# Attention layer on TensorE: a new order of units over two sets of PSUM banks

### Which function is being tuned?

```python
def _L0_conv_ref(x, w_qkv, w_out, b_out):
    qkv = jnp.einsum('bhwc,cf->bhwf', x, w_qkv)
    qkv = qkv.reshape(B, n, 3, HEADS, DIM_HEAD)
    q, k, v = (qkv[:, :, i].transpose(0, 2, 3, 1) for i in range(3))
    q = jax.nn.softmax(q, axis=-2) * SCALE      # over the 32 channels of a head
    k = jax.nn.softmax(k, axis=-1)              # over the 1024 points
    context = jnp.einsum('bhdn,bhen->bhde', k, v)
    out = jnp.einsum('bhde,bhdn->bhen', context, q)
    out = out.transpose(0, 3, 1, 2).reshape(B, H, W, HIDDEN)
    return jnp.einsum('bhwc,cd->bhwd', out, w_out) + b_out
...
x = x + _L0_conv_ref(_gn(x), L0_conv_w_qkv, L0_conv_w_out, L0_conv_b_out)
x = x + _L1_conv_ref(_gn(x), L1_conv_W, L1_conv_b)
```

### What does the change do?

In layer 0 the units are placed anew on the two sets. The first half of the keys goes to `second`, so that both halves can stand at the same time; the turned keys go to `first`; the first half of the values goes to `second`. The second half of the queries no longer waits for the first values, but for the first half's shift alone. ScalarE and VectorE get a new order that follows from this. The sums and their adding to `x` are made by halves; in the last group they go to banks 0 and 1. Both halves of the queries are normalised on GpSimd, where it was one on each of GpSimd and VectorE. The bias comes in one transfer with a semaphore of its own that TensorE doesn't wait for, layer 1's seven tables are loaded during layer 0, and the `keep_warm` counts are 3 at the start, 3 more at the end of layer 0 and 1 at the start of layer 1, where they were 5, 0 and 8.

```diff
-        LOADS = 16 * (3 + Q)
+        LOADS = 16 * 3
...
-            for q in range(Q):
-                sp.dma_start(bo[quadrant(q), :], b_out).then_inc(s["w_loaded"], 16)
+            sp.dma_start(bo[:], b_out).then_inc(s["b_loaded"], 16)
+            for tile, table in const["later"]:
+                sp.dma_start(tile, table).then_inc(const["later_loaded"], 16)
...
-            for g in range(G):
-                pool.wait_ge(s["q_rec"], 2 * g + 1)
-                pool.wait_ge(s["q_exp"], 2 * g + 1)
-                nc.gpsimd.tensor_tensor(qs[:, 0], qs[:, 0], qrec[:, 0].unsqueeze(2).broadcast_to([P, Q * 4 * HEADS, DH]),
+            for n in range(2 * G):
+                half = n % 2
+                pool.wait_ge(s["q_rec"], n + 1)
+                pool.wait_ge(s["q_exp"], n + 1)
+                nc.gpsimd.tensor_tensor(qs[:, half], qs[:, half],
+                                        qrec[:, half].unsqueeze(2).broadcast_to([P, Q * 4 * HEADS, DH]),
                                         ALU.mult).then_inc(s["q_normed"], 1)
...
             def keys(g, half):
                 pe.wait_ge(s["xn_ready"], g + 1)
-                if half == 1:
-                    pe.wait_ge(s["k_max"], 2 * g + 1)
-                elif g > 0:
-                    pe.wait_ge(s["v_copied"], 2 * g)
+                if g > 0:
+                    pe.wait_ge(s["v_copied"], 2 * g - 1 + half)
+                if half == 0 and g > 1:
+                    pe.wait_ge(s["y_added"], 2 * (g - 1))
                 for q in range(Q):
-                    mm = pe.matmul(psum[:, q, :], w3[quadrant(q), HID:2 * HID],
+                    mm = pe.matmul(psum[:, Q * (1 - half) + q, :], w3[quadrant(q), HID:2 * HID],
                                    xn[quadrant(q), g % 2, half * BANK:(half + 1) * BANK], start=True, stop=True)
                 mm.then_inc(s["k_done"], 1)
@@ -162,20 +165,26 @@
                 if half == 0:
                     pe.wait_ge(s["k_max"], 2 * g + 2)
                 else:
-                    pe.wait_ge(s["v_copied"], 2 * g + 1)
+                    pe.wait_ge(s["q_shifted"], 2 * g + 1)
                 points(g, half, 0, lambda q: w3[quadrant(q), 0:HID]).then_inc(s["q_done"], 1)
             def values(g, half):
-                pe.wait_ge(s["q_shifted"], 2 * g + half + 1)
-                pe.wait_ge(s["wv_copied"], 1)
-                points(g, half, 0, lambda q: wv[quadrant(q)].rearrange("p h c -> p (h c)")).then_inc(s["v_done"], 1)
+                if half == 1:
+                    pe.wait_ge(s["t_exp"], 2 * g + 2)
+                elif g > 0:
+                    pe.wait_ge(s["gw_scaled"], g)
+                else:
+                    pe.wait_ge(s["wv_copied"], 1)
+                    pe.wait_ge(s["row_copied"], 1)
+                points(g, half, Q * (1 - half), lambda q: wv[quadrant(q)].rearrange("p h c -> p (h c)"))\
+                    .then_inc(s["v_done"], 1)
             def row(g):
                 pe.wait_ge(s["k_neg"], g + 1)
                 if g > 0:
-                    pe.wait_ge(s["qt_copied"], 2 * Q * g)
+                    pe.wait_ge(s["qt_copied"], 2 * Q * (g - 1) + Q)
                 pe.matmul(psum[:, Q, 0:P], kz[:].rearrange("p q c -> p (q c)"), const["ident"][:], start=True, stop=True)\
                   .then_inc(s["row_done"], 1)
@@ -184,12 +193,11 @@
                 if half == 1:
                     pe.wait_ge(s["t_exp"], 2 * g + 1)
                 else:
+                    pe.wait_ge(s["q_shifted"], 2 * g + 2)
                     pe.wait_ge(s["row_copied"], g + 1)
-                    if g > 0:
-                        pe.wait_ge(s["y_added"], g)
-                points(g, half, Q, lambda q: w3[quadrant(q), HID:2 * HID], more=True)
+                points(g, half, 0, lambda q: w3[quadrant(q), HID:2 * HID], more=True)
                 for q in range(Q):
-                    mm = pe.matmul(psum[:, Q + q, :].rearrange("p (j k) -> p j k", k=HID), ones[quadrant(q), :],
+                    mm = pe.matmul(psum[:, q, :].rearrange("p (j k) -> p j k", k=HID), ones[quadrant(q), :],
                                    krow[quadrant(q), :].unsqueeze(1).broadcast_to([C, 4, HID]), start=False, stop=True)
                 mm.then_inc(s["t_done"], 1)
@@ -197,6 +205,8 @@
                 pe.wait_ge(s["t_exp"], 2 * g + 2)
                 pe.wait_ge(s["v_copied"], 2 * g + 2)
+                if g + 1 < G:
+                    pe.wait_ge(s["qt_copied"], 2 * Q * g + 2 * Q)
                 for q in range(Q):
                     for n in range(NCH):
                         half, j = divmod(n, 4)
@@ -208,63 +218,66 @@
             def turn_queries(g, half):
                 pe.wait_ge(s["q_normed"], 2 * g + half + 1)
-                if half == 0:
-                    pe.wait_ge(s["t_exp"], 2 * g + 2)
+                if half == 0 and g + 1 < G:
+                    pe.wait_ge(s["k_max"], 2 * g + 3)
+                if half == 0 and g + 1 == G:
+                    pe.wait_ge(s["y_added"], 2 * g)
                 for q in range(Q):
-                    if half == 0 and q == Q - 1:
-                        pe.wait_ge(s["gw_scaled"], g + 1)
                     if half == 1:
                         pe.wait_ge(s["qt_copied"], 2 * Q * g + q + 1)
+                    if half == 1 and q == Q - 1 and g + 1 < G:
+                        pe.wait_ge(s["row_copied"], g + 2)
+                    if half == 0 and q == Q - 1 and g + 1 == G:
+                        pe.wait_ge(s["gw_scaled"], G)
                     for j in range(4):
                         mm = pe.transpose(psum[:, Q + (q + 1) % Q, j * P:(j + 1) * P],
                                           qs[:, half, HEADS * (4 * q + j):HEADS * (4 * q + j + 1), :], const["ident"][:])
                     mm.then_inc(s["qt_done"], 1)
-            def sums(g):
+            def sums(g, half):
                 pe.wait_ge(s["gw_scaled"], g + 1)
-                pe.wait_ge(s["qt_copied"], 2 * Q * (g + 1))
-                for half in range(NH):
-                    for q in range(Q):
-                        mm = pe.matmul(psum[quadrant(q), Q + 1 + half, :], gw[:, q, :], qt[:, q, half * BANK:(half + 1) * BANK],
-                                       start=True, stop=True)
+                if g + 1 < G:
+                    pe.wait_ge(s["v_copied"], 2 * (g + 1) + 1)
+                pe.wait_ge(s["qt_copied"], 2 * Q * g + Q * (half + 1))
+                for q in range(Q):
+                    mm = pe.matmul(psum[quadrant(q), (Q + 1 if g + 1 < G else 0) + half, :], gw[:, q, :],
+                                   qt[:, q, half * BANK:(half + 1) * BANK], start=True, stop=True)
                 mm.then_inc(s["y_done"], 1)
             pe.wait_ge(const["loaded"], const["count"])
-            keep_warm(pe, psum[:, 0, :], const, 5)
+            keep_warm(pe, psum[:, 0, :], const, 3)
             pe.wait_ge(s["w_loaded"], LOADS)
             for h in range(HEADS):
                 mm = pe.matmul(psum[:, Q + h, 0:C], wvt[C * h:C * h + C, :], wo[C * h:C * h + C, :], start=True, stop=True)
             mm.then_inc(s["wv_done"], 1)
             pe.wait_ge(s["set"], 3)
             pe.wait_ge(s["wv_copied"], 1)
-            keys(0, 0)
-            keys(0, 1)
-            queries(0, 0)
-            row(0)
-            turned_keys(0, 0)
-            values(0, 0)
-            turned_keys(0, 1)
-            queries(0, 1)
-            values(0, 1)
-            for g in range(1, G):
+            for g in range(G):
                 keys(g, 0)
-                context(g - 1)
                 keys(g, 1)
-                turn_queries(g - 1, 0)
+                if g > 0:
+                    turn_queries(g - 1, 0)
                 queries(g, 0)
-                turn_queries(g - 1, 1)
-                sums(g - 1)
+                row(g)
+                if g > 0:
+                    turn_queries(g - 1, 1)
+                queries(g, 1)
+                if g > 0:
+                    context(g - 1)
+                turned_keys(g, 0)
                 values(g, 0)
-                row(g)
-                queries(g, 1)
-                turned_keys(g, 0)
+                turned_keys(g, 1)
+                if g > 0:
+                    sums(g - 1, 0)
+                    sums(g - 1, 1)
                 values(g, 1)
-                turned_keys(g, 1)
             context(G - 1)
             turn_queries(G - 1, 0)
             turn_queries(G - 1, 1)
-            sums(G - 1)
+            sums(G - 1, 0)
+            sums(G - 1, 1)
+            keep_warm(pe, psum[:, 7, :], const, 3)
...
             act.wait_ge(s["wv_done"], 1)
             act.copy(wv[:], psum[:, Q:2 * Q, 0:C]).then_inc(s["wv_copied"], 1)
-            copy_row(0)
-            exp_keys(0, 0)
-            exp_queries(0, 0)
-            copy_values(0, 0)
-            exp_keys(0, 1)
-            exp_queries(0, 1)
-            copy_values(0, 1)
-            for g in range(1, G):
-                copy_queries(g - 1, 0)
```

(145 more changed lines are left out.)

### What did one profiled run look like?

How to read it: one execution, slowest core, us unless ns; L and a number is a source line. 1 busy time by engine, 2 the same in 40 slices (tenths; PEclk the granted TensorE clock), 3 DMA queues, 4 the chain that set the end, 5 groups by cost and what they waited for, 6 DMA issues and landing times. The chain is left out here.

```text
span 902.7 us, 18458 instructions
## 1 busy us (share of the span) xinstructions
PE 706.7 (78%) x8126; PEld 315.8 (35%) x8126; DVE 596.0 (66%) x507; ACT 384.4 (43%) x407; POOL 260.0 (29%) x147
## 2 busy tenths in 40 slices
PE   5576665796568989988998655799987996994976
PEld 3454444663111212212221233344446325431332
DVE  3676875453589988989898743463334264559885
ACT  0433544031377878878887121412111220497000
POOL 1201101123787787787776420100000000000000
PEclk8687898898889999999999987799999887997989
DMA  3000000149788898899885333000002122000112
GB/s 111 1 3 3 1 3 2 46 121 254 203 225 220 208 230 219 212 223 224 209 204 133 65 39 52 29 0 0 1 0 54 40 70 116 1 0 0 47 46 93
DMA packets 42618, 83.68 MB, mean 93 GB/s; under 512 B 23083, under 2 KB 26630, under 8 KB 42191
## 3 DMA queue, kind: packets, MB, share of 16 engines
q1 hardware_dynamic: 40050, 76.58, 33.8%
q0 software_dynamic: 2112, 4.98, 1.9%
q10 hardware_dynamic: 384, 1.05, 0.6%
HBM read 66.07 MB, written 12.32 MB: 87 GB/s over the span
## 5 line engine op out<-in xcount | busy, mean ns | idle before, releaser
L651 POOL TENSOR_SCALAR l_ramp<-l_ramp 128x1024 f32<-128x1024 f32 x64 | 178.9, 2797 | 64.1 <-ACT l_ramp L809 64.0
L906 DVE SCALAR_TENSOR_TENSOR l_prod<-l_ramp,psum 128x2048 f32<-128x2048 f32 x64 | 146.3, 2286 | 26.1 <-PE psum L735 14.5
L1093 PE MATMUL psum<-l2a_context,l2a_tz 128*128 128x496 f32 (+3 forms) x240 | 101.8, 587 | 14.8 <-DVE l2a_tz L1034 14.8
L735 PE MATMUL psum<-l_ramp,l_xs 32*32 32x512 f32 x2048 | 75.4, 611 | 32.3 <-DVE l_prod L906 27.1
L822 ACT ACTIVATE l_ramp<-l_ramp,l_shift 128x1536 f32<-128x1536 f32 x64 | 100.3, 1568 | 0.0
L898 DVE TENSOR_SCALAR l_ramp<-psum 128x1024 f32<-128x1024 f32 x64 | 78.0, 1219 | 8.9 <-PE psum L706 8.9
L809 ACT ACTIVATE l_ramp<-psum 128x1024 f32<-128x1024 f32 x64 | 65.6, 1025 | 36.9 <-PE psum L714 36.9
L1093 PEld LDWEIGHTS psum<-l2a_context,l2a_tz 128*128 128x128 f32 x240 | 46.5, 194 | 69.5 <-issue 54.6
L746 PE MATMUL psum<-l_prod,l_rsum 128*32 128x512 f32 x512 | 67.8, 606 | 1.5 <-DVE l_prod L906 1.5
L1515 POOL MEMSET l_half_one<- 128x1 f32 x1 | 0.1, 100 | 186.6 <-POOLq L973 186.6
L43 PE MATMUL psum<-c_ident 128*128 128x128 f32 x288 | 42.8, 321 | 11.1 <-PEq L60 4.8
(11 more groups left out here) (231 smaller groups left out, 1113.9 us busy)
## 6 DMA issues: line engine op xcount, KB each, us to landing
l_ramp<-l_rows SPq DMA_DIRECT2D x256, 192.0 KB, 4.2
l_c<-l_terms SPq DMA_DIRECT2D x8, 480.0 KB, 7.3
l_terms<-l_split SPq DMA_DIRECT2D x16, 192.0 KB, 5.1
x<-in_x_dram SPq DMA_DIRECT2D x4, 512.0 KB, 6.5
l_images<-l_ramp POOLq DMA_DIRECT2D x16, 128.0 KB, 3.8
l_rows<-l_prod SPq DMA_DIRECT2D x16, 128.0 KB, 6.5
l_xw<-l_images POOLq DMA_DIRECT2D x4, 512.0 KB, 4.9
l_xr<-x SPq DMA_DIRECT2D x16, 128.0 KB, 2.8
```

Of the source, the lines that this page charges most:

```text
L651: nc.gpsimd.tensor_scalar(both, both, 1.0, None, ALU.min).then_inc(s["clipped_singles"], 1)
L735: mm = pe.matmul(sums_ps[C * j:C * j + C, i, :], xs[C * i:C * i + C, g % 2, q, Q * sel + j, :], ramp1[C * i:C * i + C, n % (AHEAD + 1), j, ...
L906: dve.scalar_tensor_tensor(prod[:, n // Q % 2, n % Q].rearrange("p i n -> p (i n)"), ramp0[:, n % RING, :], 1.0, sums_ps.rearrange("p i n ...
L1093: mm = pe.matmul(out[:, :, lo:hi], tz[:, cg, ROWS[l] + reach + d, :, :], context[:, l % 2, cg, :, lo + d:hi + d], start=(d == 0), stop=(d ...
```

### How long did it take before?

| what | value |
|---|---|
| median of 3 runs | 909.21 us (907.49 to 909.67) |
| the profiled execution, its own time | 904.53 us |
| its span | 902.7 us |
| PE, DVE, ACT, POOL busy over the span | 706.7, 596.0, 384.4, 260.0 us |
| layer 0, up to its last instruction on GpSimd | about 167.2 us |
| 44.7 to 80 us: PE, DVE, ACT busy of 35.3 us | 24.31, 25.34, 13.69 us |
| 80 to 115 us: PE, DVE, ACT busy of 35.0 us | 23.23, 25.43, 15.47 us |
| granted TensorE clock, 0 to 44.7, 44.7 to 80, 80 to 115, 115 to 152 us | 0.76, 0.79, 0.84, 0.91 |

### What was predicted before the run?

Layer 0 was taken as set by a chain between TensorE and VectorE. Opening 3, three periods 16, layer 1's start 8.5 and tail 1 gave about 28 us off, 1 us lost later: 882 us, range 873 to 893.

### Faster or slower?

New time over old: 0.9595, so faster.

The changed kernel took 873.52 us (median of 4, 865.21 to 875.76) beside 909.07 us before (median of 4, 907.49 to 909.67): a ratio of 0.9595, interval 0.9531 to 0.9659. Timed again in a later comparison it took 873.97 us (6 runs) beside 903.35 us (17 runs), a ratio of 0.9648, interval 0.9592 to 0.9705. So it is faster, by 29 to 36 us as the medians have it. Medians are of all runs; the ratios leave out those over 1.5% above the fastest run of the same kernel.

A forecast was written before the change was run, and what follows sets the result against it.

The forecast's parts named there:

- the opening: Layer 0's start: TensorE stood until 13.20 for the bias; about 4 us come off, some given back, 3 in the sum.
- the start of layer 1: With one round of identity products and the tables loaded in layer 0, the convolutions start some 8.5 us sooner.
- the sum of the terms: Whole kernel: 3 + 16 + 8.5 and 1 for the tail, about 28 us off.
- 1 us lost again: Whole kernel: of the about 28 us off, 1 us is allowed to be lost later.
- The waits between the engines: Layer 0's later groups: most of VectorE's 6.4 us idle per group goes; period 29 to 30 us in place of 35.
- a gap before the second queries: Layer 0's groups: a cost set against the gains in the period, with no size of its own.
- a chain behind the second shift: Layer 0's groups: turned keys, exponential and copies, a cost set against the gains, with no size of its own.
- the tail: A term of 1 us off in the sum, beside some 16 us over three periods of layer 0.
- The pass moved to GpSimd: Layer 0's later groups: one pass of 2.3 us moves from VectorE to GpSimd, counted within the period.
- The way in which it could have been slower: Whole kernel: the outcome slower than before, given a chance of 0.03.

### Why was the prediction right in direction and wrong in its time?

I forecast 882 us, with a range of 873 to 893. Measured were 873.52 us as a median and, by the ratio of the runs, 872.2 us (0.9595 x 909.07), just under the range. I forecast 27 us less than before; the medians differ by 35.6 us.

**The main cause.** Layer 0 became shorter because the units of TensorE were placed anew on the two bank sets and half of the normalisation went to GpSimd. With these alone (the sums by halves among them), the opening and the start of layer 1 left as before, layer 0 ended at 150.6 us in place of 167.2 and the kernel took 16.6 us less (886.78 beside 903.35 us). In the changed kernel two groups of layer 0 took 59.07 us where it was 69.55, of which VectorE worked 4.2 us less and waited 6.2 us less. The rest is the start of layer 1, with seven rounds of identity products gone and the tables loaded early (8.7 us: the first convolution starts 1.7 us behind layer 0 in place of 10.4), and the opening (about 5 us: the first keys' maximum starts at 10.58 us in place of 15.25).

**The step that failed: the base, and the range about it.** I took the sum of the terms, 28 us off and 1 us lost again, from one profile, and subtracted it from a median of three runs, 909.2 us, with a range too narrow for how far executions differ on top of that. The traces bear the sum out: the profiled executions differ by 28.8 us. But that of the kernel before (904.53 us) was faster than all its other runs in that comparison (907.49 to 909.67), and that of the changed kernel (875.76) the slowest of its four; those two distances make up 6.8 us of the 8.6 that were missing. In later comparisons the kernel before had medians of 903.35, 901.76 and 906.07 us, over 894.95 to 908.02 us in the 30 runs compared in the first two, while the changed kernel repeated its time (873.97 us) and was 29.4 us faster. So the base was 3 to 7 us higher than it came again, and why it was isn't known. The remaining 1.8 us are no more than the 2 us by which I had under-sized the opening. That the median still lies inside the range, by half a microsecond, is no merit of the forecast.

**The waits between the engines: right in kind, and nearly in size.** I said that most of the 6.4 us per group that VectorE waited for the keys would go, and that a gap before the second queries and a chain behind the second shift would take some back. The wait for the keys fell from 19.2 to 4.9 us over three groups, while those ahead of the queries' maxima grew from 4.2 to 7.7 and those ahead of the adding of the sums from 1.0 to 9.0 us. From one group's first maximum to the next's it took 30.8 and 28.3 us where it was 35.1 and 34.5; from the last one to the end of layer 0 45.0 us where it was 50.7. That is 4.3 + 6.2 + 5.7 = 16.2 us beside a forecast of 16 and 1 for the tail.

**The pass moved to GpSimd: right in kind, its size not forecast by itself.** I counted it in the period at 2.3 us per group. Put back on VectorE in the new order, it stood between the last sums and the next maximum with no idle time on either side, and made two groups 5.1 us longer (64.17 us, beside 59.07). Layer 0 ended 6.3 to 8.1 us later, of which 2.9 to 4.1 us arose in group 0, where the pass also waited for GpSimd's half, and the kernel took 12.2 us more by the medians of 4 and 6 runs; 4 us or more of that no stage shows. Moved alone in the old order, layer 0 ended 5 to 10 us sooner than 167.2 us in three profiles, and in time nothing that twelve runs could tell (901.36 beside 901.76 us), where a second kernel with the start of layer 1 changed too gained some 4 us by it. The new places without the moved pass took about 10 us off layer 0: it ended at 152.2 us, of which the opening is 5, beside 167.2. Both are needed, and the split between them is known only to a few microseconds. On GpSimd a pass takes 3.64 us where VectorE takes 2.28, a factor of 1.6. Even so the kernel with the pass back on VectorE was the slower one (886.17 beside 873.97 us).

**The opening: under-sized, and read wrong in part.** I took 4 us for the wait for the bias and let the new order give 1 of them back. The first maximum starts 4.7 us sooner and group 1's 5.0 us sooner (41.89 for 46.93): nothing was given back in group 0. TensorE did not stand for 4 us: it worked on identity products until 10.93 us and waited for the bias for 2.27 us only. The other 2.4 us come from three rounds of products in place of five, which I had no term for.

**The start of layer 1: right in size, not in full shown.** Forecast 8.5 us, measured 8.7. With eight rounds of products put back and the tables left early, the convolutions again started 7.8 us behind layer 0, when the products ended: the products held them. Behind the products stood the tables, the last of which landed at about 173.0 us, so by an estimate 4.1 of the 8.7 us need the tables loaded early; no run has the one without the other. I allowed 1 us to be lost later. From the first convolution to the end the kernel before took 725.1 and 729.8 us in two profiles and the changed one 726.1 us in both, so a loss of that size can't be told.

**The way in which it could have been slower: it came in part and stayed small.** The 0.03 for slower was for TensorE at the lower clock in the new order, also in the convolutions. Before, the first queries of group 1 took 2.09 us at a granted clock of 0.50, those of groups 2 and 3 1.17 us at 1.00. That gaps bring the lower clock was not shown: in the kernel before, the queries behind a gap of 2.07 us took 2.09 us and those behind one of 2.04 us took 1.17 us. After the change the first queries of groups 1 to 3 took 1.17 us each time. The second queries, behind a gap of 2.57 us, took 2.00 and 2.07 us in groups 1 and 2 and 1.17 us in group 3. Within each of the two groups 32 products of the same size took 1.17 us again, at 70.06 and 89.92 us. The granted clock was 0.94 from 70 to 128 us of the changed kernel, beside 0.84 and 0.91 from 80 to 152 us before, and the first convolution took 9.75 us (9.76 before). In the first 40 us it was 0.77 (0.79 before).

### What carries over to other kernels?

Where no engine is busy all the time, look at which unit each wait ends on and which buffer the unit stands in: two halves placed in different bank sets can run behind each other, as both halves of the keys did here in one piece of 2.00 us, and a pass on the engine of the chain can be worth moving even to one that takes 1.6 times as long (here 3.64 us for 2.28). A long run of identity products can itself stand on the path: here one round in place of eight, with three more at the end of layer 0, left the convolution at the same 9.75 us. Whether those three were needed was not tried. Look also at what stands behind the wait that you remove, here the tables behind the products. Before you take a difference read from one profile off a median, find out by how much executions of the same kernel spread, and make the range at least as wide.

### What did the runs show of the hardware?

TensorE's granted clock differs between executions of the same instructions. In layer 2's second part, which is the same in all kernels here, it was 0.93 in one profile and 0.78 in another, and the stretch took 74.9 and 85.3 us; over eleven profiles of eight kernels its length lay between these two. In the kernel before, the same 32 products of the queries took 1.17 us at a granted clock of 1.00 (groups 2 and 3) and 2.09 us at 0.50 (group 1). Where the lower clock falls differs too: in two profiles of the changed kernel the second queries of group 2 took 2.07 and 1.17 us, both behind a gap of 2.57 us.

A gain in an early layer and the time of the whole kernel need not agree in a single run: the kernel with the pass moved alone was 11.5 us ahead at its first convolution in its first profile and only 3.3 us ahead at its end (899.4 beside 902.7 us). Its twelve runs gained nothing in time and had a mean granted clock of 0.895 beside 0.902. Why its later layers met the lower clock wasn't found; in a second profile they took 726.0 us from the first convolution, beside 725.1 and 729.8 us in the kernel before.
